# Attention heads: flag product moved to the first piece of scores, flag collection and branch moved to earlier chunks

## The chip, the cores and the metric

The kernel runs on one core of a Trainium2 chip. The metric is the device time of one execution in microseconds, the median of three runs. Five engines work side by side, each with an instruction queue of its own: TensorE (PE in the profile, its weight loads PEld), VectorE (DVE), ScalarE (ACT), GpSimd (POOL) and SyncE (SP, which issues transfers here). They order one another by semaphores.

## What is computed

The reference runs a deformable convolution on eight images of 64 channels and 56 x 56 pixels, then two attention layers on the 3,136 tokens of each image, then a mixture of experts. Nearly the whole time goes into the attention's top-32 selection, cut here to what matters:

```
scores = jnp.einsum('bhqd,bhkd->bhqk', q, kk) * scale
vals, idx = jax.lax.top_k(scores, 32)
w = jax.nn.softmax(vals, axis=-1)
vg = jnp.take_along_axis(v[:, :, None, :, :], idx[..., None], axis=3)
out = jnp.einsum('bhqk,bhqkd->bhqd', w, vg)
```

There are 64 heads (8 images by 8 heads, head size 8) in each of the two layers, and each query row has 3,136 scores, of which the largest 32 count.

## The kernel before, in words

`attend` works through blocks of eight heads; a head is 25 **tiles** of 128 query rows (the last has 64). Sixteen blocks (eight in each layer) make 3,200 tiles.

For a tile, PE makes the scores in four **pieces** of 2, 2, 2 and 1 products of 448 columns (line 289), and ACT copies each piece from PSUM into the tile `S` (line 421). `S` is a ring of eight tiles. DVE sweeps a tile in 32 **chunks** of 98 scores and takes the eight largest of each with one MAX8 (line 510). Chunk 0 waits for piece 0, chunk 9 for piece 1, chunk 18 for piece 2, chunk 27 for piece 3 (semaphore `a_ev`). After every odd chunk, DVE does one of ten **candidate steps** of the tile before (`candidates`): two reductions, three rounds of MAX8 and MATCH_REPLACE8 (lines 537 and 538), the last MAX8, which gives the row's threshold (line 542, semaphore `found`), and `doubt` (line 546, semaphore `viol`). Each step waits on the one before it (semaphore `step`), and `doubt` waits on `found`. The ten steps stand behind chunks 1, 3, ... 19.

`doubt` writes a flag into `VI` for each row in which the short cut of eight per chunk may have lost one of the 32 largest. The tiles of a head are in six check groups (0-3, 4-7, 8-11, 12-15, 16-19 and 20-24). Three tiles after a group's last one:

- PE sums the group's flags with one product by ones (`flag`, line 297). It waits for `viol` of the group's last tile.
- DVE copies the sums to SBUF (`collect`, lines 561 and 562; waits for that product).
- DVE reads the largest sum into a register and branches on it (`check`, lines 568 and 569). Where a tile is flagged, `search` finds its 32 largest again over the whole row (lines 583 to 590). It first waits until the masks of the whole group are made (`masks_made`).
- The chunk's MAX8 behind the branch raises `s_free`.

So the check tiles are those at places 6, 10, 14, 18 and 22 of a head and place 2 of the next one. ACT's copy of a tile's first piece waits for `s_free` of the group whose tile held that place in the ring eight tiles ago. The copies that wait so are those at places 8, 12, 16, 20, 24 and, for the last group, place 3 of the next head, one tile behind its check.

POOL makes eight of ten **masks** (which scores lie under the threshold, line 232, after `found`) and ACT the other two (line 430). PE's second pass (`fill`) makes the scores again, transposed, for a set of four query tiles (line 327), and adds the masks (line 336). ACT takes the exponentials into `W` (line 451), and PE multiplies them with the values (line 372). Score pieces and second-pass units share three pairs of PSUM banks in one order (`works`), and PE makes entry w+3 of it once ACT has emptied entry w.

Of the kernel before, what the change touches and what calls it, by code (L numbers as in the profile page):

```python
# [21 lines left out]
NT = -(-TOK // 128)  # L22
# [6 lines left out]
def tile_rows(t):  # L29

    return min(128, TOK - 128 * (t % NT))
# [83 lines left out]
def attend(nc, m, base, n):  # L115
# [4 lines left out]
    with semaphores(nc, *names) as sems, nc.Block() as block:  # L120
# [12 lines left out]
        SLOTS = NA if n else NE  # L133
        DELAY = HOLD if n else 0
        first_unit = [next(e for e, (s, _) in enumerate(units) if s == k) for k in range(len(sets))] + [NE]
        batch = [sum(batch_ends(sets[s][1], p) for s, p in units[:e]) for e in range(NE + 1)]

# [12 lines left out]
        def pair(w):  # L150
            return 2 * (w % PAIRS_)

        def units_through(i):

            return first_unit[max(s for s, (j, _) in enumerate(sets) if j <= i) + 1]
# [4 lines left out]
        def side(i):  # L160
            return i % 2
# [107 lines left out]
        def _(pe):  # L269
            def freed(w):  # L270
                if w >= PAIRS_:
                    kind, x = works[w - PAIRS_]
                    pe.wait_ge(a_ev if kind == "score" else e_exp, x + 1)

            def scores(a):
                tile, c = divmod(a, AP)
                i, t = divmod(tile, NT)
                if c == 2:
                    for k in range(len(CHECKS)):
                        before = tile - LATE - CHECKS[k][-1]  # L280
                        if before >= 0 and before % NT == 0:
                            flag(before // NT, k)
                if t == 0 and c == 0 and i >= 1:
                    pe.wait_ge(q_in, 96 * i)
                freed(score_at[a])
                rows = tile_rows(t)
                for j in range(PIECES[c]):
                    at = CW * (sum(PIECES[:c]) + j)
                    mm = pe.matmul(bank[pair(score_at[a]) + j][0:rows, 0:CW], m.Q[0:ZERO_TO, side(i), 128 * t:128 * t + rows],  # L289
                                   m.K[0:ZERO_TO, side(i), at:at + CW], start=True, stop=True)  # L290
                mm.then_inc(a_mm, 1)

            def flag(i, k):

                at = slice(CHECKS[k][0], CHECKS[k][-1] + 1)
                pe.wait_ge(viol, NT * i + CHECKS[k][-1] + 1)
                pe.matmul(flags[:, at], m.ones[:, 0:1], m.VI[:, at], start=True, stop=True).then_inc(flag_mm, 1)
# [86 lines left out]
            def produce(w):  # L384
                if w < len(works):
                    kind, x = works[w]
                    if kind == "score":
                        scores(x)
                    else:
                        fill(x)  # L390
# [105 lines left out]
        def _(dve):  # L496
# [9 lines left out]
            def part_top(tile, k, checked=False):  # L506
                rows = tile_rows(tile % NT)
                if k == 0 or piece_of(k) > piece_of(k - 1):
                    dve.wait_ge(a_ev, AP * tile + piece_of(k) + 1)
                ins = dve.max(m.C[0:rows, tile % 2, TOP_AT + k:RANKED:CHUNKS],  # L510
                              m.S[0:rows, slot(tile), CHUNK * k:CHUNK * k + CHUNK])
                if k == CHUNKS - 1:
                    ins.then_inc(tops, 1)
                if checked:
                    ins.then_inc(s_free, 1)
# [40 lines left out]
            def collect(i, g):  # L556

                done = len(CHECKS) * i + g + 1
                at = slice(CHECKS[g][0], CHECKS[g][-1] + 1)
                dve.wait_ge(flag_mm, done)  # L560
                dve.tensor_copy(m.FI[32:33, at], flags[:, at]).then_inc(flag_in, 1)
                dve.tensor_reduce(m.FI[32:33, 31:32], flags[:, at], AX.X, ALU.max).then_inc(flag_in, 1)

            def check(i, g):

                checked = CHECKS[g]
                dve.wait_ge(flag_in, 2 * (len(CHECKS) * i + g + 1))
                flagged = nc.vector.value_load(m.FI[32:33, 31:32], min_val=0, max_val=128)
                with nc.vector.If(flagged > 0):
                    masks_made(dve, NT * i + checked[-1])  # L570
                    for t in checked:
                        n_t = nc.vector.value_load(m.FI[32:33, t:t + 1], min_val=0, max_val=128)
                        with nc.vector.If(n_t > 0):
                            search(i, t)
# [18 lines left out]
            for tile in range(TILES):  # L593
                steps = candidates(tile - 1) if tile else []
                for k in range(CHUNKS):
                    checked = False
                    for g in range(len(CHECKS)):
                        before = tile - LATE - CHECKS[g][-1]
                        if k == 14 and before >= 0 and before % NT == 0:
                            collect(before // NT, g)  # L600
                        if k == 24 and before >= 0 and before % NT == 0:
                            check(before // NT, g)
                            checked = True
                    part_top(tile, k, checked)
                    if k % 2 == 1 and steps:
                        steps.pop(0)()
                for remaining in steps:
                    remaining()
# [1635 lines left out]
```

## Time and profile before

| | us |
|---|---|
| median of 3 runs | 30405.15 (30398.51 to 30405.98) |
| the profiled execution's own time | 30381.44 |
| its span (first to last instruction) | 30379.5 |
| DVE busy in the span | 27069.0 |
| PE, ACT, POOL busy | 24990.1, 22900.0, 22243.9 |

The span is the profiled time less 1.9 us. Two stretches, from 2136 to 15139 us and from 16088 to 28951 us, are the heads of the two layers. What lies outside them is not touched by the change. In a row of waits, the engine and line ahead of the arrow waited for the one behind it; "issue" means that the trace names no releaser within the last microsecond.

### The profile page before, as it was taken

Reading aid. Unit: us, or ns where it says so; the run is one execution under the profiler, and the core shown is the slowest. Engines: PE = TensorE matmul, PEld = TensorE weight load, DVE = VectorE, ACT = ScalarE, POOL = GpSimd, SP = SyncE. Lnnn points to the kernel's source line nnn. Section 1 sums busy time; section 2 is a strip of 40 time slices with the busy share of each in tenths; the row PEclk is TensorE's granted clock in tenths of the full one; section 3 lists DMA queues with packets and bytes.
Section 4 is the critical chain, followed back from the end, with each engine's and each line's share of the span. In section 5 each row is a group of like instructions: output and inputs, shape, how many; then the busy total and the mean of one; then the engine's idle time right before and its main releaser. Section 6 shows DMA issues by size and latency. Waiting matters only on the chain. (4 is left out here: it accounts for less than half of the span.)

```text
span 30379.5 us, 621383 instructions
## 1 busy us (share of the span) xinstructions
PE 24990.1 (82%) x191144; PEld 11508.9 (38%) x191145; DVE 27069.0 (89%) x155048; ACT 22900.0 (75%) x28537; POOL 22243.9 (73%) x8112
## 2 busy tenths in 40 slices
PE   7968887788888888988857989798888887898858
PEld 5743333333333333433323434343333333333322
DVE  6759999999999999999968999999999999999975
ACT  2238887788888888978827989798888877888833
POOL 0028887788888888988807989798888887898810
PEclk8989999899999999999968999899999998999969
DMA  1010000000000000000010000000000000000011
GB/s 48 14 67 6 5 6 5 5 6 5 6 6 6 6 5 6 6 6 6 5 61 26 6 6 6 5 7 5 6 6 6 5 6 5 6 6 6 6 47 52
DMA packets 125486, 383.01 MB, mean 13 GB/s; under 512 B 24964, under 2 KB 83220, under 8 KB 110040
## 3 DMA queue, kind: packets, MB, share of 16 engines
q1 hardware_dynamic: 118968, 324.00, 3.3%
q8 instruction: 1549, 25.38, 0.4%
q14 instruction: 2537, 20.78, 0.2%
q10 hardware_dynamic: 2432, 12.85, 0.1%
HBM read 207.77 MB, written 129.00 MB: 11 GB/s over the span
## 5 line engine op out<-in xcount | busy, mean ns | idle before, releaser
L232 POOL TENSOR_SCALAR Z<-S,M 128x3136 uint8<-128x3136 f32 (+1 forms) x2560 | 21012.5, 8215 | 3344.0 <-PE banks L336 3005.6
L510 DVE MAX8 C<-S 128x8 f32<-128x98 f32 x102400 | 19689.9, 252 | 1105.4 <-ACT S L421 973.3
L421 ACT COPY S<-banks 128x896 f32<-128x896 f32 (+1 forms) x12800 | 10249.1, 820 | 1859.6 <-DVE C L510 906.7
L451 ACT ACTIVATE W<-banks 128x1024 f32<-128x1024 f32 (+1 forms) x9524 | 9790.6, 1028 | 1876.7 <-PE banks L336 1804.6
L289 PE MATMUL banks<-K,Q 96*128 96x448 bf16 x22400 | 6461.5, 366 | 2384.9 <-ACT W L451 1379.3
L327 PE MATMUL banks<-Q,K 99*128 99x512 bf16 (+2 forms) x22550 | 6326.1, 365 | 1421.3 <-ACT S L421 858.1
L372 PE MATMUL banks<-W,V 128*32 128x512 f32 (+1 forms) x45100 | 6744.7, 574 | 108.9 <-ACT W L454 78.9
L336 PE MATMUL banks<-NEG,Z 128*128 128x128 bf16 (+3 forms) x64350 | 6196.4, 221 | 0.0
L336 PEld LDWEIGHTS banks<-NEG,Z 128*128 128x128 fp8e4 (+1 forms) x64350 | 5018.5, 100 | 2013.7 <-issue 192.8
L327 PEld LDWEIGHTS banks<-Q,K 99*128 99x128 bf16 (+1 forms) x22550 | 1629.6, 98 | 6123.7 <-ACT S L421 2923.5
L336 PE MATMUL banks<-NEG,ZA 128*128 128x128 bf16 (+1 forms) x16100 | 3584.0, 223 | 0.0
L289 PEld LDWEIGHTS banks<-K,Q 96*128 96x128 bf16 x22400 | 1626.0, 99 | 4878.3 <-ACT S L421 2222.5
L537 DVE MAX8 M<-C 128x8 f32<-128x104 f32 x9600 | 2400.8, 250 | 1.6
L538 DVE MATCH_REPLACE8 C<-M,C 128x104 f32<-128x104 f32 x9600 | 2400.0, 250 | 0.0
L372 PEld LDWEIGHTS banks<-W,V 128*32 128x32 f32 x45100 | 1131.3, 110 | 1959.0 <-issue 1621.7
L430 ACT ACTIVATE ZA<-S,M 128x3136 bf16<-128x3136 f32 x640 | 1869.9, 2922 | 0.0
L336 PEld LDWEIGHTS banks<-NEG,ZA 128*128 128x128 bf16 (+1 forms) x16100 | 1609.0, 100 | 402.7 <-issue 36.2
L892 POOL MEMSET dc_tap<- 128x5600 f32 x14 | 66.7, 4769 | 1459.5 <-PE banks L913 1314.6
L529 DVE MAX8 C<-C 128x8 f32<-128x160 f32 (+1 forms) x3200 | 985.0, 308 | 1.6
L950 ACT ACTIVATE dc_d<-banks,c_omb 128x224 f32<-128x224 f32 x378 | 169.1, 448 | 1027.5 <-PE banks L902 1025.8
L382 PE MATMUL banks<-O,c_fold 128*9 128x512 f32 (+1 forms) x1804 | 885.5, 574 | 33.5 <-ACT O L462 31.7
L924 PE MATMUL banks<-dc_g,c_wcv 128*128 128x224 f32 x2800 | 780.2, 361 | 104.1 <-DVE dc_g L1013 104.1
(219 smaller groups left out, 16943.5 us busy)
## 6 DMA issues: line engine op xcount, KB each, us to landing
K<-k_parts SPq DMA_DIRECT2D x130, 147.0 KB
Q<-q_parts SPq DMA_DIRECT2D x130, 147.0 KB
q_parts<-pj_parts SPq DMA_DIRECT2D x24, 784.0 KB, 4.7
k_parts<-pj_parts SPq DMA_DIRECT2D x24, 784.0 KB, 7.7
V<-v_rows SPq DMA_DIRECT2D x130, 112.5 KB, 7.5
v_rows<-pj_vt SPq DMA_DIRECT2D x8, 1800.0 KB, 11.9
att<-OS SPq DMA_DIRECT2D x772, 18.0 KB
K<-k_parts SPq DMA_DIRECT2D x130, 98.0 KB
```

The source lines that it names most:

```text
L232: pool.tensor_scalar(mask_at(tile)[0:rows, :].bitcast(U8), m.S[0:rows, slot(tile), :], m.M8[0:rows, side(i), t, 31:32], None, ALU.is_lt).t ...
L289: mm = pe.matmul(bank[pair(score_at[a]) + j][0:rows, 0:CW], m.Q[0:ZERO_TO, side(i), 128 * t:128 * t + rows], m.K[0:ZERO_TO, side(i), at:at ...
L327: pe.matmul(bank[b + x // per][0:rows, at:at + w], m.K[0:MAX_AT + 3, side(i), 128 * k:128 * k + rows], m.Q[0:MAX_AT + 3, side(i), QW * g:Q ...
L336: mm = pe.matmul(bank[b + x // per][0:rows, at:at + cols], mask_at(NT * i + t)[:, 128 * k:128 * k + rows], m.NEG[:, 0:cols], start=False, ...
L372: mm = pe.matmul(psO[32 * (k % 4):32 * (k % 4) + 32, 0:w], m.V1[0:rows, side(i), k, :], m.W[0:rows, at, x // per, w * (x % per):w * (x % p ...
L421: act.copy(m.S[0:rows, slot(tile), at:at + CW * w].rearrange("p (a n) -> p a n", a=w), m.AB[0:rows, pair(score_at[a]):pair(score_at[a]) + ...
L430: act.activation(mask_at(tile)[0:rows, :], m.S[0:rows, slot(tile), :], ACT.Relu, bias=m.M8[0:rows, side(i), t, 31:32], scale=-1.0).then_in ...
L451: ins = act.activation(m.W[:, e % 4, 0:n_banks, :], m.AB[:, b:b + n_banks, :], ACT.Exp)
L510: ins = dve.max(m.C[0:rows, tile % 2, TOP_AT + k:RANKED:CHUNKS], m.S[0:rows, slot(tile), CHUNK * k:CHUNK * k + CHUNK])
L529: return dve.max(C[:, 0:8], C[:, LOW_AT:RANKED])
L537: steps.append(lambda r=r: chained(lambda: dve.max(top(r), few)))
L538: steps.append(lambda r=r: chained(lambda: dve.match_replace(few, top(r), few, LOW)))
```

## The change

In a check tile, PE's flag product goes ahead of the first piece of scores (it stood ahead of the third), `collect` goes to chunk 6 (from 14) and the branch, with the search that hangs on it and the rise of `s_free` behind it, to chunk 14 (from 24). Nothing is added or taken away.

```
-                if c == 2:
+                if c == 0:
                     for k in range(len(CHECKS)):
                         before = tile - LATE - CHECKS[k][-1]
                         if before >= 0 and before % NT == 0:
                             flag(before // NT, k)
...
+                        if k == 6 and before >= 0 and before % NT == 0:
+                            collect(before // NT, g)
                         if k == 14 and before >= 0 and before % NT == 0:
-                            collect(before // NT, g)
-                        if k == 24 and before >= 0 and before % NT == 0:
                             check(before // NT, g)
                             checked = True
```

On DVE, in the first check tile of a block, before: the rows are MAX8 of chunks (L510), candidate steps (L537 to L546), the collection (L561, L562) and the branch (L568, L569).

```order
L561 CAST FI<-banks 1x4
L562 TENSOR_REDUCE FI<-banks 1x1
L510 MAX C<-S 128x8 x2
L538 MATCH_REPLACE C<-M,C 128x104
L510 MAX C<-S 128x8 x2
L542 MAX M<-C 128x8
L510 MAX C<-S 128x8 x2
L546 TENSOR_SCALAR VI<-C,M 128x1
L510 MAX C<-S 128x8 x4
L568 TENSOR_LOAD FI
L568 ISA x2
L569 COMPARE_AND_BRANCH
```

The same place of the changed kernel:

```order
L562 TENSOR_REDUCE FI<-banks 1x1
L510 MAX C<-S 128x8 x2
L538 MATCH_REPLACE C<-M,C 128x104
L510 MAX C<-S 128x8 x2
L537 MAX M<-C 128x8
L510 MAX C<-S 128x8 x2
L538 MATCH_REPLACE C<-M,C 128x104
L510 MAX C<-S 128x8 x2
L537 MAX M<-C 128x8
L568 TENSOR_LOAD FI
L568 ISA x2
L569 COMPARE_AND_BRANCH
```

The branch stood behind four chunks without a step; now it stands right behind a candidate step that waits on the step before it, and three steps of the tile are still to come.

On PE, two check tiles further on in the same block, the difference of the two (L289 score products, L327 and L336 the second pass, L372 the products with the values, L297 the flag product):

```order
-L289 MATMUL banks<-K,Q 128x448 x2
-L327 MATMUL banks<-Q,K 128x512 x2
-L336 MATMUL banks<-NEG,Z 128x128 x3
-L336 MATMUL banks<-NEG,ZA 128x128
-L336 MATMUL banks<-NEG,Z 128x128 x3
-L336 MATMUL banks<-NEG,ZA 128x128
-L289 MATMUL banks<-K,Q 128x448 x2
-L372 MATMUL banks<-W,V 32x512 x4
 L297 MATMUL banks<-VI,c_ones 1x4
+L289 MATMUL banks<-K,Q 128x448 x2
+L327 MATMUL banks<-Q,K 128x512 x2
```

The flag product is now ahead of the tile's first score product instead of two pieces later, and so is its wait for `viol`.

## Rows read from the trace of the kernel before

**Rows 1.** The page's first part: busy time, share of the span, instructions.
```profile
PE 24990.1 (82%) x191144; PEld 11508.9 (38%) x191145; DVE 27069.0 (89%) x155048; ACT 22900.0 (75%) x28537; POOL 22243.9 (73%) x8112
```

**Rows 2.** Windows, both layers' heads: length, busy PE, PEld, DVE, ACT, POOL, clock.
```profile
2135.90:15139.40 13003.50, 10956.88 (x88046) 4843.20 (x88045) 12171.94 (x73028) 10846.95 (x13250) 11016.73 (x4018) 0.93 0.02 6
16088.10:28950.90 12862.80, 10923.44 (x88046) 4833.81 (x88045) 12065.21 (x72984) 10843.01 (x13249) 11015.02 (x4018) 0.94 0.02 6
```

**Rows 3.** Waits of DVE, whole span: us in total, times, longest.
```profile
DVE C L510 <- ACT S L421: 973.3, 1034, 15.9
DVE FI L561 <- PE banks L297: 291.1, 101, 15.3
DVE S L583 <- issue: 168.5, 42, 11.2
```

**Rows 4.** Waits of ACT and of POOL, whole span.
```profile
ACT S L421 <- DVE C L510: 906.7, 67, 56.6
...
POOL Z L232 <- PE banks L336: 3005.6, 533, 60.9
```

**Rows 5.** One head without a search: its window, and all waits of DVE in it.
```profile
12494.30:12682.00 187.70, 169.33 (x1380) 75.44 (x1376) 179.98 (x1138) 169.19 (x208) 172.41 (x64) 0.97 0.02 6
...
DVE C L510 <- ACT S L421: 7.0, 8, 1.7
```

**Rows 6.** Timeline of DVE, a check tile in which DVE does not wait: start, us.
```profile
3024.61 0.25 DVE L538 MATCH_REPLACE8 C<-M,C 128x104 f32<-128x104 f32 x1
...
3025.11 0.25 DVE L537 MAX8 M<-C 128x8 f32<-128x104 f32 x1
3025.39 0.15 DVE L561 CAST FI<-banks 1x4 int32<-1x4 f32 x1
...
3025.65 0.43 DVE L510 MAX8 C<-S 128x8 f32<-128x98 f32 x2
...
3026.55 0.25 DVE L542 MAX8 M<-C 128x8 f32<-128x104 f32 x1
...
3027.54 0.42 DVE L510 MAX8 C<-S 128x8 f32<-128x98 f32 x2
...
3028.00 0.27 DVE L510 MAX8 C<-S 128x8 f32<-128x98 f32 x1
```

**Rows 7.** The branch's own instructions: ns min/median/max, first and last start us.
```profile
L568 DVEq TENSOR_LOAD <-FI x768: 299/303/482, 2183.4 to 28968.1; - x192
L569 DVEq COMPARE_BRANCH  x768: 50/63/72, 2184.2 to 28968.7; - x192
```

**Rows 8.** Timeline of DVE around the first branch (chunk 18 waits here).
```profile
2181.16 0.15 DVE L561 CAST FI<-banks 1x4 int32<-1x4 f32 x1 [0.73 <-PE banks L297]
...
2182.32 0.25 DVE L542 MAX8 M<-C 128x8 f32<-128x104 f32 x1
2183.35 0.43 DVE L510 MAX8 C<-S 128x8 f32<-128x98 f32 x2 [0.78 <-ACT S L421]
```

**Rows 9.** All waits of DVE for scores in a head with two searches.
```profile
DVE C L510 <- ACT S L421: 0.2, 1, 0.2
```

**Rows 10.** Timelines around one search: DVE, then POOL's masks.
```profile
7849.26 0.74 DVE L510 MAX8 C<-S 128x8 f32<-128x98 f32 x4
7857.17 0.09 DVE L583 MATCH_VALUE_LOAD S<-M,S 128x8 f32 x1 [7.17 <-issue]
...
7846.43 16.42 POOL L232 TENSOR_SCALAR Z<-S,M 128x3136 uint8<-128x3136 f32 x2
```

**Rows 11.** PE and DVE four tiles after that search (place 18; `doubt` of 15).
```profile
7899.04 0.92 PE L289 MATMUL banks<-K,Q 96*128 96x448 bf16 x4
...
7898.29 0.26 DVE L546 TENSOR_SCALAR VI<-C,M 128x1 f32<-128x1 f32 x1
```

**Rows 12.** ACT's copy at place 3 of two heads, with its wait for `s_free`.
```profile
7569.92 1.71 ACT L421 COPY S<-banks 128x896 f32<-128x896 f32 x2 [5.80 <-DVE C L510]
...
20051.63 1.71 ACT L421 COPY S<-banks 128x896 f32<-128x896 f32 x2 [0.91 <-DVE C L510]
```

More of the change, by code:

```diff
@@ L277, in scores @@
                 i, t = divmod(tile, NT)
-                if c == 2:
+                if c == 0:
                     for k in range(len(CHECKS)):
@@ L598, in _ @@
                         before = tile - LATE - CHECKS[g][-1]
+                        if k == 6 and before >= 0 and before % NT == 0:
+                            collect(before // NT, g)
                         if k == 14 and before >= 0 and before % NT == 0:
-                            collect(before // NT, g)
-                        if k == 24 and before >= 0 and before % NT == 0:
                             check(before // NT, g)
```

## The prediction

> **What bounds the kernel now.** I read the shares first, then the windows of the two layers' heads, then the waits, then single timelines. VectorE (DVE) is the busiest engine [rows 1] and in the heads it is busy 12,172 of 13,003 us [rows 2]. That looks like the bound, but the waits say otherwise: DVE waits 1,034 times for scores that ACT has not yet copied, 973 us in all, while ACT waits for DVE only 67 times [rows 3, 4], and POOL waits 3,006 us for PE [rows 4]. A head without a search shows it best [rows 5]: it takes 187.7 us, DVE works 180.0 of them and waits 7.0 for scores, and PE, ACT and POOL work 169 to 172 each. These three feed one another in a ring (PE's next entry needs a bank that ACT has emptied, POOL's next mask needs a buffer that PE has read), and the ring, not DVE, sets the pace of such a head. DVE has about 7 us to spare in it. I take that as the frame: work added to DVE costs nothing until the 7 us are used up, and what counts is where DVE holds ACT or PE.
>
> **The branch.** What does it cost at chunk 24? In an undisturbed check tile the step with `found` ends at 3026.55 + 0.25 = 3026.80, and the MAX8 behind the branch starts at 3028.00, that is 1.20 us later [rows 6]. The reason is that the branch's load starts only when everything ahead of it has its semaphores: in the first check tile the load starts at 2183.4 [rows 7], right behind the MAX8 of chunk 18 that waited for scores until 2183.35, although `found` had been ready since 2182.57 [rows 8]. At chunk 24 DVE still has queued chunks to run meanwhile, until 3027.54 + 2 x 0.165 = 3027.87 (0.165 us is the distance of neighbours, three of them between 3024.61 and 3025.11). So the hole is 3028.00 - 3027.87 = 0.13 us.
>
> At chunk 14 the last semaphore ahead of the branch is that of the MATCH_REPLACE8 behind chunk 11, since the step behind chunk 13 waits for it. In the same rows it ends at 3024.61 + 0.25 = 3024.86. The work queued behind it ends at 3025.11 + 0.165 = 3025.28, and the MAX8 behind the branch would come 1.20 us after 3024.86, at 3026.06. The hole grows to 0.78 us, by 0.65. With 768 branches [rows 7] that is 768 x 0.65 = 499 us of DVE. The bounds are 0 (the sequencer reads on past the wait) and 1.07 a branch (no cover at all), 822 us; I take 0.65, because [rows 6, 8] show the same order of events twice.
>
> The Trainium skill, "Perfetto Trace Analysis", DVE / Act Engine Instruction, says that a waiting instruction stands in a wait queue while the sequencer decodes the next, and "Advanced Engine Details and Errata", Engine Queue Depths, gives VectorE a queue of 8. By that the branch would be read ahead and the hole would stay near 0.13; [rows 7, 8] speak against it, since the load did not pass seven queued instructions. It is the third rival below.
>
> How much of it shows? Six holes a head are 6 x 0.65 = 3.9 us, less than the 7.0 us of waiting. In a check tile that waits (0.73 us at the collection and 0.78 at chunk 18, [rows 8]) the hole lies ahead of chunk 18 and vanishes in that wait at once. Of the 128 heads 118 wait 3.9 us or more; ten, around searches, wait less, one only 0.2 us [rows 9]. There some 2 us a head are exposed, though the next head's waits take back most of it. I put **+10 us**.
>
> **The collection** costs the same at chunk 6 as at chunk 14: from 3025.28 to 3025.65 is 0.37 us [rows 6]. DVE's 291 us of waiting for the flag product [rows 3] are no gain. They arise where PE is late with the third piece, and four chunks later DVE waits for that same piece (0.73, then 0.78, [rows 8]); the wait only changes its name, to the one for scores. The product itself can no longer be late, because chunk 0 needs scores that PE makes after it.
>
> **The searches.** 45 branches lead to 46 searches. Ahead of them DVE idles up to 11.2 us [rows 3], because the masks are not made [rows 10]: DVE runs out of work at 7850.0, POOL's first of two masks of 8.21 us ends at 7854.6, and the search starts at 7857.17. In 39 of the 45, by the masks' ends, the group's last mask comes after the branch. There an earlier branch only waits longer and the search ends at the same time. `s_free` gains nothing, and ten chunks and their steps, 3028.00 - 3025.65 = 2.35 us less the hole, so 2.2, now come behind the search instead of under the wait. DVE is 39 x 2.2 = 86 us later behind searches, with PE and ACT no later: this too goes into later waits for scores.
>
> **The flag product.** Now PE's wait for `viol` stands two pieces earlier. Where the ring sets the pace, PE comes to the third piece of a check tile when DVE is at chunk 14 of that same tile (DVE waits 0.73 us for the product there, [rows 8]), so it comes to the first piece during the tile before. The flag of the tile three back was written one tile earlier still, so that wait is over. Behind a search it isn't: PE reached place 18 at 7899.04, and `doubt` of tile 15 had ended at 7898.29 + 0.26 = 7898.55, only 0.49 us before [rows 11]. With DVE 2.2 us later, PE would stand 2.2 - 0.49 = 1.7 us there, and behind PE's wait stand the scores, the second pass and the value products of all later entries, for which ACT waits. 39 x 1.7 = 66 us is the upper bound, 0 the lower; much of it is lead that the wait at place 3 takes from ACT anyway (below), so I put **+40 us**.
>
> **The earlier `s_free`.** This is what the change can give. Of ACT's 67 waits for DVE [rows 4], 25 of 25 us or more are searches, and 42 short ones, 100 us in all, stand at place 3 (one at place 20), where the release comes only one tile ahead. 23 of them are short (mostly 0.9 us), 19 are 1.3 to 5.8 us, and one of each kind stands in [rows 12]. The release comes 2.35 - 0.78 = 1.57 us earlier. That ends the short ones, 20 us, and gives at most 1.57 us for each of the others, 30 us. The long ones follow searches, where DVE is now later by the 2.2 us of above, so I take little of them: **-25 us**, with bounds of 0 and -50.
>
> **Sum.** 10 + 40 - 25 = +25 us on the profiled 30,381 us, 0.1%. The median of the runs is 24 us above that execution; on the median the forecast is 30,405 + 25 = **30,430 us**. About 0.2%, 61 us, is the least that a measurement of this kernel can tell from no change, so I call it the same.
>
> **Rivals.**
> - *The holes become the bound (slower).* Place: DVE at chunk 14, 768 times. The point from which it decides is 7.0 / 6 = 1.17 us a branch in a steady head, and less behind searches. For it: with 180.0 + 3.9 of 187.7 us DVE would be 98% busy, so any lost lead shows at once, and PE's holds take lead away. Against it: [rows 5]. If a quarter of the 499 us shows beyond the sum, the time is 30,430 + 125 = 30,555; all of it would be 30,930.
> - *The masks don't hold the searches (faster).* If POOL's masks move earlier with the rest, the search begins 1.57 us earlier and ACT and PE stand still that much less: 45 x 1.57 = 71 us, with the full 50 at place 3 and no holds: 30,405 - 121 + 10 = 30,294. Against it are [rows 10]: POOL sets that time.
> - *The hole doesn't grow.* The branch is read ahead, nothing is exposed, and the release is 2.35 - 0.13 = 2.2 us earlier: about 30,405 - 30 + 20 = 30,395.
>
> **How the numbers follow.** The forecast has 0.46, slower holes 0.33, faster searches 0.13, a hole that stays small 0.08. Forecast and third rival lie within 0.2%: same 0.54, slower 0.33, faster 0.13. The range reaches down to the whole gain at place 3 with part of the second rival, 30,330, and up to a quarter of the holes shown, 30,560.
>
> **What would show it.** In the changed kernel's trace: the MAX8 behind an unsearched branch starts some 0.78 us after the work ahead of it ends, and a check tile that does not wait takes 0.65 us longer. DVE's wait for scores falls from 973 us by 300 to 400, and its wait for the flag product (291) is nearly gone. The idle time ahead of searches grows by some 80 us. The short waits of ACT at place 3 vanish. PE stands 1 to 2 us ahead of flag products behind searches. A steady head still takes 187.7 us; if it takes 190 or more, the frame is wrong and the ring does wait for DVE. If the idle time ahead of searches doesn't grow, the second rival holds.

## The result, and the profile after

The changed kernel takes 30,470.6 us (median of 16 runs, 30,455.5 to 30,485.7). The kernel before, run beside it on the same chip, takes 30,400.3 us (16 runs, 30,380.7 to 30,414.1). The ratio is 1.0023, with a 95% interval of 1.0016 to 1.0031: the change costs 70 us, at the edge of what I called the same. The forecast was +25 us and the range holds the result, but the parts of the sum did not come out as they were put. Most of what follows is about a large cost and a large gain that nearly cancel.

The page of the changed kernel, its span and busy times (answers to [rows 1]):

```profile
span 30466.8 us, 621383 instructions
...
PE 25082.2 (82%) x191144; PEld 11518.4 (38%) x191145; DVE 27037.8 (89%) x155048; ACT 22891.7 (75%) x28537; POOL 22230.2 (73%) x8112
```

The span grew by 87.3 us (30,379.5 before), with the same instructions and, PE apart, nearly the same busy times. PE is busy 92 us longer, and its granted clock is at 0.5 for 5,134 us instead of 5,029. That alone does not make a kernel longer: the one below with the last group moved and covered has 5,076 us at that clock, and its span is 66 us shorter than before. The waits of the changed kernel, whole span (us in total, times, longest), for DVE, ACT and POOL; they answer to [rows 3, 4]:

```profile
DVE C L510 <- ACT S L421: 669.1, 624, 16.0
DVE C L510 <- issue: 543.8, 745, 3.7
DVE S L583 <- issue: 211.9, 36, 11.2
DVE FI L561 <- PE banks L297: 203.6, 16, 14.1
...
ACT S L421 <- DVE C L510: 870.9, 44, 56.2
...
POOL Z L232 <- PE banks L336: 2671.3, 528, 60.5
POOL Z L232 <- DVE M L542: 918.4, 50, 50.6
```

Two of these lines need their partners of the kernel before, which [rows 3, 4] don't hold:

```profile
DVE C L510 <- issue: 77.5, 37, 3.7
...
POOL Z L232 <- DVE M L542: 338.3, 16, 50.4
```

DVE's waits for scores fell by 304 us, and "issue" ahead of its MAX8 rose by 466 us in 708 more places. These are the holes behind the branches, 466 / 708 = 0.66 us each. The last line of each fence is one that I had not looked at ahead of time: POOL waits 580 us more for `found`, and 334 us less for PE.

A steady head of the changed kernel, its window (length, busy PE, PEld, DVE, ACT, POOL, clock) and all waits of DVE in it; it answers to [rows 5]:

```profile
12526.40:12713.90 187.50, 169.44 (x1380) 74.60 (x1376) 179.56 (x1138) 169.09 (x209) 172.28 (x64) 0.97 0.02 6
...
DVE C L510 <- issue: 4.0, 6, 0.8
DVE C L510 <- ACT S L421: 3.5, 4, 1.3
```

The holes (4.0 us) took the place of waits for scores (7.0 us before, 3.5 now), and the head did not get longer: the frame holds here. One check tile of it in DVE's timeline (start, us; in brackets the idle time ahead), as [rows 6] of before:

```profile
12543.76 0.25 DVE L538 MATCH_REPLACE8 C<-M,C 128x104 f32<-128x104 f32 x1
12543.93 0.42 DVE L510 MAX8 C<-S 128x8 f32<-128x98 f32 x2
12544.26 0.25 DVE L537 MAX8 M<-C 128x8 f32<-128x104 f32 x1
12545.36 0.43 DVE L510 MAX8 C<-S 128x8 f32<-128x98 f32 x2 [0.85 <-issue]
```

The MAX8 at 12545.36 is the one behind the branch. It comes 0.85 us after the last work ahead of it, where I had worked out 0.78, and 1.35 us after the end of the step behind chunk 11 (12543.76 + 0.25 = 12544.01), where I had taken 1.20.

**Where the 87 us are.** I cut both traces at the first chunk of each head and added up the 128 heads by kind, with the stretches between blocks apart:

| heads | number | after less before, us |
|---|---|---|
| first of a block, no search in it | 12 | +17.6 |
| inner, no search in it or just before | 51 | +28.8 (187.33 to 187.90 each) |
| inner, behind a head with a search | 18 | -15.5 |
| with a search, not last of a block (39 searches) | 31 | +57.5 (226.40 to 228.25 each) |
| last of a block | 16 | +15.0 |
| between blocks | | -18 |

By this cut the largest part stands in the heads with searches. Two cautions belong to it. Each trace is one execution, and the 16 runs of the kernel before spread over 33 us, so a difference of some 20 us in the table says little. And DVE is late against the other engines behind a search: cut at ACT's copy of each head's first piece instead, the 31 heads with searches come to +29.8 us and the 51 inner ones to +30.5 us.

### The profile page after: what moved, and what is told of

Read it like the earlier page. It is cut to its first block and busy times, and to the rows that moved or that the text cites. A ratio compares the mean times of both kernels' runs of the same rounds, so it can differ in the third digit from the quotient of the medians.

```text
span 30466.8 us, 621383 instructions
## 1 busy us (share of the span) xinstructions
PE 25082.2 (82%) x191144; PEld 11518.4 (38%) x191145; DVE 27037.8 (89%) x155048; ACT 22891.7 (75%) x28537; POOL 22230.2 (73%) x8112
## 5 line engine op out<-in xcount | busy, mean ns | idle before, releaser
L510 DVE MAX8 C<-S 128x8 f32<-128x98 f32 x102400 | 19608.0, 252 | 1245.4 <-ACT S L421 669.1
L289 PE MATMUL banks<-K,Q 96*128 96x448 bf16 x22400 | 6463.0, 366 | 2318.1 <-ACT W L451 1351.8
L327 PE MATMUL banks<-Q,K 99*128 99x512 bf16 (+2 forms) x22550 | 6347.5, 366 | 1432.8 <-ACT S L421 877.0
L372 PE MATMUL banks<-W,V 128*32 128x512 f32 (+1 forms) x45100 | 6773.8, 575 | 108.9 <-ACT W L454 78.9
L336 PE MATMUL banks<-NEG,Z 128*128 128x128 bf16 (+3 forms) x64350 | 6215.8, 222 | 0.0
L336 PEld LDWEIGHTS banks<-NEG,Z 128*128 128x128 fp8e4 (+1 forms) x64350 | 5033.7, 100 | 2024.6 <-issue 212.0
L327 PEld LDWEIGHTS banks<-Q,K 99*128 99x128 bf16 (+1 forms) x22550 | 1640.5, 98 | 6148.2 <-ACT S L421 2963.3
L336 PE MATMUL banks<-NEG,ZA 128*128 128x128 bf16 (+1 forms) x16100 | 3591.0, 223 | 0.0
L289 PEld LDWEIGHTS banks<-K,Q 96*128 96x128 bf16 x22400 | 1616.1, 99 | 4902.0 <-ACT S L421 2389.0
L537 DVE MAX8 M<-C 128x8 f32<-128x104 f32 x9600 | 2403.2, 250 | 1.6
L372 PEld LDWEIGHTS banks<-W,V 128*32 128x32 f32 x45100 | 1129.0, 110 | 1954.8 <-issue 1615.6
L336 PEld LDWEIGHTS banks<-NEG,ZA 128*128 128x128 bf16 (+1 forms) x16100 | 1614.1, 100 | 407.8 <-issue 45.1
```

Source lines behind the costliest of these rows:

```text
L327: pe.matmul(bank[b + x // per][0:rows, at:at + w], m.K[0:MAX_AT + 3, side(i), 128 * k:128 * k + rows], m.Q[0:MAX_AT + 3, side(i), QW * g:Q ...
L336: mm = pe.matmul(bank[b + x // per][0:rows, at:at + cols], mask_at(NT * i + t)[:, 128 * k:128 * k + rows], m.NEG[:, 0:cols], start=False, ...
L372: mm = pe.matmul(psO[32 * (k % 4):32 * (k % 4) + 32, 0:w], m.V1[0:rows, side(i), k, :], m.W[0:rows, at, x // per, w * (x % per):w * (x % p ...
L537: steps.append(lambda r=r: chained(lambda: dve.max(top(r), few)))
```

## The experiments

The expectations tell three theories apart. By theory 1 (A in later runs) the loss comes around the searches: the branch waits for the masks, and what now stands behind a search comes late. By theory 2 (C without searches) the holes are the loss, as the first rival has it. By theory 3 (B) the place of the flag product costs PE the time wherever it stands. The runs on one group or the other five state their theories in their own words. No run was made for the row on `found`; it is taken up last. Medians stand against those of the kernel before on the same chip: 30,384.0 for the first four kernels, 30,388.4 for the next four, 30,395.7 for the last four.

### The parts, one after the other

Flag product alone, rest as before:

```
-                if c == 2:
+                if c == 0:
```

> Only PE's flag product moves (first piece); DVE collects at chunk 14 and branches at chunk 24, as before. Theory 1 (the loss comes from searches: an earlier branch only waits longer for the masks and pushes ten chunks behind the search, after which PE is held at the flag product; holes are covered in heads without a search): PE's margin behind a search was 0.49 us, so nearly no hold without the later DVE; within 15 us of before. Theory 2 (the holes of 0.65 us at 768 branches are the loss): same as before. Theory 3 (the place of the flag product alone costs PE the time): 50 to 80 us above before, and waits of PE for doubt's flag as in the changed kernel (149 us).

Measured: 30,433.7 us, 1.0017 (1.0008 to 1.0026), +50 us. In its trace PE and its weight loads are idle ahead of the flag product for `viol` 22 times, and DVE waits for scores more than before:

```profile
  DVE VI L546: 14.0, 22
```

```profile
DVE C L510 <- ACT S L421: 1076.4, 1041, 15.9
```

So this part alone costs some 50 us, but 14 us of standing don't explain that. Flag product and collection, branch and release left at 24 (against the changed kernel):

```
-                        if k == 14 and before >= 0 and before % NT == 0:
+                        if k == 24 and before >= 0 and before % NT == 0:
                             check(before // NT, g)
                             checked = True
```

> As the changed kernel, but the branch is back at chunk 24 (flag product first, collection at chunk 6). Theory 1: within 15 us of before, since the searches begin as before and the hole is 0.13 us. Theory 2: same as before too. Theory 3: 50 to 80 us above before. DVE's wait for the flag product (291 us before) should be nearly gone and stand as waits for scores.

Measured: 30,433.8 us, 1.0017 (1.0008 to 1.0026), the same as the kernel ahead of it. The collection costs nothing. Now the branch at 14 as well, and only `s_free` left behind chunk 24:

```
                             check(before // NT, g)
-                            checked = True
+                        if k == 24 and before >= 0 and before % NT == 0:
+                            checked = True
```

> As the changed kernel, but the semaphore that frees the ring rises at chunk 24 as before, so the branch is early for nothing. Theory 1: the gain at place 3 (at most 50 us) is lost: 20 to 40 us above the changed kernel, ACT's short waits at place 3 back at 40 or more of 100 us or more. Theory 2 (holes): the same as the changed kernel within 15 us. If the early release is worth nothing, also within 15 us.

Measured: 30,705.5 us, 1.0108 (1.0093 to 1.0124), +321 us. This decides most. It differs from the changed kernel only in when `s_free` rises, and that is worth 321 - 70 = 251 us. Its waits of ACT:

```profile
ACT S L421 <- DVE C L510: 1095.6, 133, 58.4
```

Of those, the short ones at place 3 are 105, with 234.6 us (41 and 100.0 us before, 19 and 70.3 after the change). The number alone says little, since the flag product alone makes them 105 too, with 104.5 us; flag product and collection have 38, with 92.1 us. Against that kernel, the 51 inner heads without a search have 69 us more of these waits (80.4 against 11.1) and are 77 us longer. So in these heads the holes do stop the ring, at one place: where the release comes one tile ahead of its user. The 31 heads with searches are 117 us longer than in that kernel; there the release also comes ten chunks later behind a search, and this run does not part the two.

The changed kernel with cover for the branch (`stop` is true in a check tile; the steps behind chunks 11 and 13 move behind the branch):

```
-                    if k % 2 == 1 and steps:
+                    if k % 2 == 1 and steps and not (stop and k in (11, 13)):
```

> As the changed kernel, but in check tiles the candidate steps behind chunks 11 and 13 move behind the branch (steps stand behind 1 to 9 and 15 to 23), so that four chunks without a step stand ahead of the branch and the hole should fall from 0.78 to about 0.13 us; a check tile that does not wait takes 7.60 us again. Theory 1: holes are covered except around searches, so 10 to 25 us below the changed kernel and still above before. Theory 2: 60 to 100 us below the changed kernel, at or under before. Theory 3: as the changed kernel.

Measured: 30,424.2 us, 1.0015 (1.0006 to 1.0024), +40 us. The waits of DVE and POOL:

```profile
DVE C L510 <- issue: 78.4, 47, 3.6
...
POOL Z L232 <- DVE M L542: 939.9, 48, 50.7
```

The holes are gone, 543.8 to 78.4 us, as before the change. So it is the step that waits on its neighbour, ahead of the branch, that makes the hole, and unwaiting chunks ahead of it cover it. The time fell by 30 us by the medians, but the two intervals overlap. POOL's wait for `found` stays, and the heads with searches are still 52.5 us longer than before.

### Without searches

Both kernels with the branch never taken (the 46 searches are left out):

```
-                with nc.vector.If(flagged > 0):
+                with nc.vector.If(flagged > 127):
```

> The kernel before with the branch's comparison set so that no search is ever entered (flag sum over 127 instead of over 0): the flags, the collection, the load and the branch stay, the 46 searches are left out, so a few rows keep their short-cut choice. Reference point for the next one; a search costs some 34 us, so about 30384 - 46 x 34 = 28820 us, with PE, ACT and POOL as busy as before.

> The changed kernel with the 46 searches left out in the same way. Theory A (the loss of the change sits around the searches): within 30 us of the kernel before without searches. Theory B (the flag product ahead of the first piece costs PE some 50 us wherever it stands, as the run with that alone suggests): 50 to 80 us above the kernel before without searches. Theory C (holes): as B, and the head without a search longer by more than 1 us in the mean.

Measured: 28,955.4 us for the kernel before (0.9527, 0.9513 to 0.9542) and 28,965.6 us for the changed one (0.9531, 0.9516 to 0.9545). They differ by 10 us, within their uncertainty. So most of the change's 70 us hangs on there being searches, though the holes are in both traces of the changed kernel ("issue" rose by 466 us with the searches and stands at 499.7 us without):

```profile
DVE C L510 <- ACT S L421: 716.9, 687, 15.1
DVE C L510 <- issue: 499.7, 752, 0.9
```

This is the changed kernel without searches: the holes went into DVE's waits for scores, which are 1,069.8 us in its partner. The earlier release has little to give here: ACT waits for DVE 19.4 us in the partner, and not at all in this kernel. A search costs (30,388 - 28,955) / 46 = 31 us, where I had put 34.

### The flag product one piece later

```
-                if c == 2:
+                if c == 1:
```

> As the kernel before, but PE's flag product ahead of the second piece (collection at chunk 14 and branch at chunk 24 stay). Theory B: half of what the first piece costs, 15 to 35 us above before. If the 50 us of the first piece come only from where PE's clock falls in a head (a pattern that any shift of PE's order reshuffles), the result is in no order between the two: anything from 50 below to 70 above, and the mean of heads without a search follows their time at the low clock at some 0.3 us for each us.

Measured: 30,415.7 us, 1.0010 (1.0001 to 1.0019), +27 us. The same, with the collection at chunk 10 and the rest of the change (against the changed kernel):

```
-                if c == 0:
+                if c == 1:
...
-                        if k == 6 and before >= 0 and before % NT == 0:
+                        if k == 10 and before >= 0 and before % NT == 0:
```

> As the changed kernel, but the flag product ahead of the second piece and the collection at chunk 10; the branch stays at chunk 14. PE's wait for doubt's flag (149 us in the changed kernel, weight loads and products together) falls under 70 us. If that hold is the searches' cost: 30 to 50 us below the changed kernel. If the ten chunks behind the search are the cost: within 15 us of the changed kernel.

Measured: 30,475.6 us, 1.0026 (1.0016 to 1.0036), +80 us. What PE waited for ahead of the flag product, first here, then in the changed kernel (us, times; weight loads and products are both counted):

```profile
  DVE VI L546: 18.5, 19
```

```profile
  DVE VI L546: 148.9, 112
  issue: 111.0, 196
  DVE FI L561: 203.6, 16
```

PE's standing is nearly gone and the time is that of the changed kernel, as expected for the case that the ten chunks behind the search are the cost. So taking this standing away (in the changed kernel 63 weight loads with 89 us, 49 products with 60 us) gave nothing back that the medians show.

### One group or the other five

The last group alone moved (product at the first piece, collection at 6, branch and release at 14), the five others as before:

```
-                        if k == 14 and before >= 0 and before % NT == 0:
+                        early = g == len(CHECKS) - 1
+                        if k == (6 if early else 14) and before >= 0 and before % NT == 0:
                             collect(before // NT, g)
-                        if k == 24 and before >= 0 and before % NT == 0:
+                        if k == (14 if early else 24) and before >= 0 and before % NT == 0:
                             check(before // NT, g)
```

> The last group alone in exactly the changed order, hole of 0.78 us and all. Adding up: changed kernel (+70) less the complement. With the complement at +130 this is -60 against before, near the version with the covered branch (-68); if the cover made the gain there, it is at -20 to +10.

Measured: 30,363.6 us, 0.9989 (0.9980 to 0.9998), -32 us. The complement, shown below, came to +243, so by adding up it should have been -173: the two halves do not add up. With the two steps behind chunks 11 and 13 of that tile moved behind the branch as well:

```
+                    stop = tile % NT == LATE - 1 and tile >= NT
...
-                    if k % 2 == 1 and steps:
+                    if k % 2 == 1 and steps and not (stop and k in (11, 13)):
```

> Only the last group of a head (whose release comes one tile ahead of its use) gets the changed order: flag product at the first piece, collection at chunk 6, branch at chunk 14 with the steps behind chunks 11 and 13 moved behind the branch; the other five groups stay as in the kernel before. Theory A: the short waits of ACT at place 3 fall from 100 to under 50 us and the searches of five groups are as before: 20 to 60 us below before. Theory B: one flag product of six is early, so 10 us above to 40 below. If the early release is worth nothing: same as before.

Measured: 30,320.5 us, 0.9978 (0.9969 to 0.9987), -68 us: faster than the kernel before, and by the two ratios (0.9978 / 1.0023 = 0.9955) some 140 us faster than the change. Its waits of DVE, ACT and POOL (here lines are two numbers higher):

```profile
DVE C L512 <- ACT S L423: 915.0, 999, 15.6
...
DVE C L512 <- issue: 77.4, 37, 3.7
...
ACT S L423 <- DVE C L512: 834.9, 42, 56.8
...
POOL Z L232 <- DVE M L544: 347.3, 19, 49.6
```

No holes, POOL's wait for `found` as before, and the short waits at place 3 down from 100.0 to 33.1 us: 67 us less waiting, 68 us less time. The two are not always so close: the version without the cover has 54 us less of these waits (46.1 left) and gains 32. The release still earlier (collection at 2, branch at 8, steps behind chunks 5 and 7 moved):

```
-                        if k == (6 if early else 14) and before >= 0 and before % NT == 0:
+                        if k == (2 if early else 14) and before >= 0 and before % NT == 0:
...
-                        if k == (14 if early else 24) and before >= 0 and before % NT == 0:
+                        if k == (8 if early else 24) and before >= 0 and before % NT == 0:
```

> As the version with the last group early and covered, but for that group the collection at chunk 2 and the branch at chunk 8 (steps behind chunks 5 and 7 moved behind it). The release comes six chunks, some 1.5 us, earlier; the short waits of ACT at place 3, 33 us there, fall to about 15: 5 to 25 us below that version, so 0.25 to 0.3 percent below before. If the rest of those waits is not on the path, the same as that version.

Measured: 30,330.7 us, 0.9979 (0.9970 to 0.9988), the same, though the short waits fell to 2.8 us. What was left of them at chunk 14 was not on the path. The opposite half, the first five groups moved and the last as before:

```
+                        early = g < len(CHECKS) - 1
```

> The complement: the first five groups of a head get the changed order (flag product at the first piece, collection at chunk 6, branch at chunk 14, no step moved), the last group stays as in the kernel before. If the loss of the change comes from the searches of these groups and its gain from the last group's earlier release, this is the loss without the gain: 100 to 160 us above before, and the short waits of ACT at place 3 are 100 us or more. If the release of the last group is not what gains, 60 to 90 us above before, as the changed kernel.

Measured: 30,638.8 us, 1.0082 (1.0068 to 1.0095), +243 us, well above what I had expected. Its waits of ACT and POOL:

```profile
ACT S L423 <- DVE C L512: 992.4, 130, 56.2
...
POOL Z L232 <- DVE M L544: 920.1, 48, 50.6
```

The short waits at place 3 are 105 again, with 182.0 us. The early branches of a head's first five groups, none of them in the tile ahead of place 3, still reach ACT there.

### The search that holds `found`

The searched heads' sums, against POOL's wait for `found`, over all kernels whose searches run:

| kernel | 31 heads with searches, us against before | POOL's wait for `found`, us |
|---|---|---|
| flag product first | +8.8 | 347.8 |
| flag and collection | +3.7 | 345.1 |
| flag second | +6.3 | 343.9 |
| last group, plain | -24.7 | 342.3 |
| last group, covered | -24.8 | 347.3 |
| last group, branch at 8 | -25.4 | 414.4 |
| **the change** | +57.5 | 918.4 |
| the change, flag second | +49.7 | 922.2 |
| the change, covered | +52.5 | 939.9 |
| first five groups | +92.8 | 920.1 |
| branch 14, release 24 | +120.3 | 912.4 |

Every kernel whose first five branches stand at chunk 14 has the longer wait, and by this cut the longer heads, and no other has. That the wait is the cause does not follow, and one search shows why. DVE and POOL of the changed kernel, around the search of [rows 10]:

```profile
7868.71 0.25 DVE L537 MAX8 M<-C 128x8 f32<-128x104 f32 x1
7877.94 0.09 DVE L583 MATCH_VALUE_LOAD S<-M,S 128x8 f32 x1 [8.98 <-issue]
...
7905.76 0.43 DVE L510 MAX8 C<-S 128x8 f32<-128x98 f32 x2 [1.27 <-issue]
...
7906.66 0.25 DVE L542 MAX8 M<-C 128x8 f32<-128x104 f32 x1
...
7867.22 8.22 POOL L232 TENSOR_SCALAR Z<-S,M 128x3136 uint8<-128x3136 f32 x1
7907.01 8.21 POOL L232 TENSOR_SCALAR Z<-S,M 128x3136 uint8<-128x3136 f32 x1 [31.56 <-DVE M L542]
7916.49 8.21 POOL L232 TENSOR_SCALAR Z<-S,M 128x3136 uint8<-128x3136 f32 x1 [1.28 <-PE banks L336]
```

The kernel before at the same search:

```profile
7885.00 1.72 DVE L510 MAX8 C<-S 128x8 f32<-128x98 f32 x10 [0.90 <-issue]
...
7894.51 8.21 POOL L232 TENSOR_SCALAR Z<-S,M 128x3136 uint8<-128x3136 f32 x1 [31.66 <-PE banks L336]
```

Before, `found` (line 542) of the tile before stood ahead of the branch, and POOL made two masks while DVE waited and searched (the `x2` of [rows 10]). Now line 542 comes behind the search, at 7906.66, and POOL makes one mask, then waits 31.56 us. The second one is made after the search, and the mask that used to come 7894.51 - 7885.00 = 9.5 us after the search's end comes 7916.49 - 7905.76 = 10.7 us after it, 1.2 us later.

But in both kernels that mask waits for PE in the end (31.66 and 1.28 us), and PE did not wait for POOL. It does the same 36 matmuls behind the search in both, without a pause. Here are these two stretches, before and after (length, busy PE, PEld, DVE, ACT, POOL, clock):

```profile
7886.31:7892.04 5.73, 5.73 (x36) 2.60 (x37) 5.73 (x38) 5.21 (x7) 0.00 (x0) 0.66 0.00 0
```

```profile
7907.07:7914.02 6.95, 6.95 (x36) 3.04 (x37) 6.95 (x46) 5.62 (x7) 6.95 (x1) 0.53 0.00 0
```

PE is busy throughout and takes 6.95 - 5.73 = 1.22 us more, at a mean granted clock of 0.53 instead of 0.66, that is longer at 1.2 GHz and shorter at 2.4. So here the 1.2 us are PE's clock after its standstill (25.91 us idle before, 25.14 after the change). That is not the rule either: over the 45 restarts of PE behind searches, its time at the low clock in the next 30 us sums to 321 us in both traces. And nobody but DVE, ahead of a search, waits for POOL's masks in either trace. Who waited for line 232 (us, times), before and after:

```profile
  DVE S L583: 174.6, 28
```

```profile
  DVE S L583: 227.9, 33
```

So POOL's longer wait is an effect of where the branch stands, and no trace shows it on the path. ACT's copies show where time is lost behind a search. Take the 38 branches that lead to the 39 searches of these heads. From the first piece two tiles behind the check tile to that of the next tile, the change loses 0.1 us on average against the kernel before (standard error 0.1). Over the tile after that, up to the first piece of the next check tile for most of them, it loses 0.5 us (0.13), just where PE stands at the flag product. With the product at the second piece this is 0.04 us. That is 38 x 0.5 = 19 us for the standing, at this one place. The rest of the searched heads' loss stays open. The ten chunks and three steps of DVE that now come behind each search are a rival that no run takes away; the direct test, all ten candidate steps ahead of a branch at 14, was not tried.

## Why the prediction came out near, point by point

The total was close by luck: two terms that were both far too small have opposite signs. By the runs that add the parts one at a time (the figures against the kernel before are uncertain by 25 to 50 us, by the intervals above, their differences by somewhat more):

| part | put at, us | measured, us |
|---|---|---|
| flag product | +40 | +50 |
| collection | 0 | 0 |
| branch at 14, with holes and searches | +10 | 321 - 50 = +271 |
| earlier `s_free` | -25 | 70 - 321 = -251 |
| sum | +25 | +70 |

The order in which the parts are added matters. The +271 is measured with the release left at 24, a kernel that the prediction did not price, and the -251 takes most of it back. Branch and release together were put at -15 and measured at +20, which the intervals hardly tell apart; it is the parts inside that were wrong.

- **The hole's size** was right: 0.66 us a branch on average against 0.65, and [rows 6, 8] were enough for it (the one check tile shown above has 0.85 us where 0.78 was worked out). The third rival, a branch that is read ahead, falls with it.
- **What covers the hole** is the step that failed. I set six holes (3.9 us) against 7.0 us of waits a head, as if DVE's lead were one account for the head. The ring has a place where the account is empty: ACT's copy at place 3 already waited in 41 heads [rows 12]. With the release left at 24 the holes show there: in the inner heads without a search, 69 us more of waiting and 77 us more time. Another 117 us of the +271 stand in heads with searches. So the first rival's mechanism was real. Its condition was wrong: what decides is not 1.17 us a branch but the lead at the tightest release.
- **The earlier `s_free`** was sized from the waits of the kernel before, at most 50 us. It had to be sized from the waits that it keeps from arising. With the last group alone it gives 32 us, and 68 us with the branch covered, where the waits fell by 54 and 67 us.
- **The searches.** That POOL's masks set the start was right. The idle time ahead of line 583 went from 211.7 to 274.9 us, +63 where I expected some 80; its three lines are 211.9, 49.7 and 13.3 us in the changed kernel. So the second rival falls. I had sent the ten chunks behind a search into later waits for scores, at no cost; yet the loss needs searches (10 us without them), and it came with the early branches of the first five groups. Of it, the trace shows some 19 us at the flag product; what the rest is stays open. I had also overlooked that `found` is raised by one of the three steps still to come behind the branch, so that POOL waits 580 us more for it. No run shows that this costs time.
- **The flag product's standing** came: 0.2 to 2.8 us at 63 weight loads, 43 of them 1 us or more, 89 us in all; PE itself stands 60 us, where I took 66 as the most. With the branch left at 24 the standing is 14 us, and yet the product alone costs 50 us, of which 8.8 stand in heads with searches. So that this part measures +50 us against my +40 is no proof of the term, but luck.
- **The signs.** DVE's waits for scores fell by 304 us (300 to 400). Its waits for the flag product fell from 291.1 to 203.6 us, from 101 times to 16: the short ones went, the long ones stayed, so "nearly gone" was wrong. Of the short waits at place 3, 22 of 41 went, where I had said that they vanish. The steady head stayed at 187.5 us; over 51 such heads the mean rose by 0.57 us.

**What stays open** is why the flag product alone costs 50 us at the first piece and 27 at the second. Its +12.6, +14.8, +22.4, +8.8 and +2.0 us lie in the five kinds of heads of the table above, at no one place. The short waits at place 3 are more (105) but not longer in sum (104.5 us). In each trace the length of the 51 inner heads goes with their time at a granted clock of 0.5 (1.2 instead of 2.4 GHz): before, 184.4 us plus 0.27 us for each us of it, with a correlation of 0.90 (0.86 to 0.99 over all kernels). Which of the two brings about the other is not shown. By this slope the clock would account for 3 of these heads' 14.8 us with the product at the first piece (11.18 us at the low clock a head, 10.98 before) and for 23 of their 27.3 us with it at the second (12.65 us), so it does not explain both. The 10 us between the two kernels without searches speak against a fixed price of the product's place, though the changed one also has its earlier release to set against such a price.

## What to carry to other kernels

Give each release its own lead: an engine may be idle 7 us a head and still have none at the one place where its user comes a tile later, so price added work there first. A branch that waits in order should move early only for the release that is waited for, with work that waits for nothing just ahead of it; here one branch of six, moved so, gives 68 us where all six cost 70. Before a branch goes ahead of other work, list what semaphores that work raises and which engines wait for them while the branch's body runs. Then ask whether anyone waits for those engines: a wait that grows by 580 us, and does so in every kernel whose searched heads are some 50 us longer or more, need not lie on the path.

## What the runs showed of the hardware

- DVE's branch starts its load only when all instructions ahead of it have their semaphores ([rows 7, 8]), and the next MAX8 comes 1.20 us ([rows 6]) to 1.35 us later: a hole that is 0.66 us longer, on average, behind a step that waits, and no longer than before where the two steps ahead of the branch were moved behind it ("issue" 543.8 us against 78.4, and 77.5 before).
- Where the kernel has no searches, the whole change, with 499.7 us of holes in DVE's work behind branches not taken, costs 10 us, within the uncertainty. With searches and the early release the change costs 70 us; with the release left at chunk 24 it costs 321 us.
- The granted clock falls to 0.5 for 5,029 us in all, in 513 falls, in the kernel before. Behind one search PE takes 6.95 us instead of 5.73 for the same 36 matmuls, at a mean clock of 0.53 instead of 0.66. The length of the 51 inner heads goes with their time at the low clock by 0.2 to 0.4 us for each us in every kernel here.
